# The normalized input of an FFN on eight cores: turned by VectorE from quarters brought by DMA, in place of TensorE transposes

**Profile.** The page is one execution under the profiler, slowest core; times in us unless marked ns, Lnnn a source line. Parts: engine busy times, 40 slices in busy tenths (PEclk is TensorE's granted clock), DMA queues, the critical chain, the costliest instruction groups (busy, mean ns, idle before and its releaser), DMA issues.

```text
span 1756.7 us, 25373 instructions; the slowest of 8 cores (1748.8 to 1756.7 us)
## 1 busy us (share of the span) xinstructions
PE 1719.7 (98%) x8704; PEld 763.9 (43%) x8704; DVE 986.6 (56%) x1531; ACT 572.7 (33%) x922; POOL 210.8 (12%) x188
## 2 busy tenths in 40 slices
PE   6999999999999999999998999999999999999998
PEld 3444444444444444444444443444444444444443
DVE  4733714516417337146153067877777777777775
ACT  2322223222222222222221145443534353534330
POOL 4000000000000000000011115222222222222000
PEclk9999999999999999999999999999999999999999
DMA  9992002002020020020277730112121212121213
GB/s 181 183 165 61 25 13 72 13 16 82 1 73 25 13 60 24 13 72 13 49 150 143 118 106 25 61 44 92 48 84 54 85 61 85 60 85 52 70 60 114
DMA packets 39390, 120.71 MB, mean 69 GB/s; under 512 B 4448, under 2 KB 12640, under 8 KB 36704
## 3 DMA queue, kind: packets, MB, share of 16 engines
q1 hardware_dynamic: 30048, 83.95, 14.2%
q0 software_dynamic: 9216, 35.14, 12.3%
HBM read 120.65 MB, written 33.55 MB: 88 GB/s over the span
## 4 chain that ended last, share of the span: by engine, by line
PE 95%; DMA 3%; ACT 1%; issue 0%; DVE 0%; POOL 0%; SPq 0%; ACTq 0%; DVEq 0%; POOLq 0%
PE ps L420 26%; PE ps L577 25%; PE ps L529 23%; PE ps L583 13%; PE ps L410 2%; PE ps L562 2%; DMA g<-gout 2%; DMA winT<-w_int 1%; PE ps L388 1%; PE ps L381 1%; PE ps L477 1%; PE ps L481 1%; PE ps L395 0%; PE ps L403 0%; DMA xh<-x 0%
## 5 line engine op out<-in xcount | busy, mean ns | idle before, releaser
L420 PE MATMUL ps<-xnT_s,Wi 128*128 128x512 bf16 x2048 | 457.1, 381 | 0.0
L577 PE MATMUL ps<-xnTB,W_in 128*128 128x512 bf16 x2048 | 453.6, 379 | 3.2 <-ACT gout L906 1.6
L529 PE MATMUL ps<-Wo,h 128*128 128x512 bf16 x2048 | 453.0, 380 | 0.0
L577 PEld LDWEIGHTS ps<-xnTB,W_in 128*128 128x128 bf16 x2048 | 194.6, 98 | 258.0 <-issue 33.0
L420 PEld LDWEIGHTS ps<-xnT_s,Wi 128*128 128x128 bf16 x2048 | 195.9, 98 | 253.9 <-issue 29.1
L529 PEld LDWEIGHTS ps<-Wo,h 128*128 128x128 bf16 x2048 | 198.9, 98 | 234.0 <-issue 3.4
L898 ACT ACTIVATE r<-ps 128x1024 bf16<-128x1024 f32 x128 | 131.1, 1025 | 319.8 <-PE ps L410 175.2
L583 PE MATMUL ps<-W_out,ybf 128*128 128x512 bf16 x1024 | 230.2, 379 | 0.0
L369 POOL COPY hcar<-hb 128x1 f32<-128x1 f32 x112 | 165.9, 1481 | 433.6 <-DVE hb L840 433.6
L728 DVE SCALAR_TENSOR_TENSOR v<-ps,w2r 128x1024 bf16<-128x1024 f32 x128 | 150.8, 1220 | 112.1 <-PE ps L410 112.1
L716 DVE TENSOR_TENSOR h<-r,w1r 128x1024 bf16<-128x1024 bf16 x128 | 87.6, 684 | 191.9 <-ACT r L898 191.8
(11 more groups left out here) (94 smaller groups left out, 845.2 us busy)
## 6 DMA issues: line engine op xcount, KB each, us to landing
xo<-x SPq DMA_DIRECT2D x32, 512.0 KB, 3.8
out<-xo SPq DMA_DIRECT2D x32, 512.0 KB, 2.7
xb<-x SPq DMA_DIRECT2D x28, 512.0 KB, 7.6
Wi<-wi POOLq DMA_DIRECT2D x16, 512.0 KB, 37.8
xnT<-xnT_s SPq DMA_DIRECT2D x8, 1024.0 KB, 7.6
Wo<-wo POOLq DMA_DIRECT2D x16, 512.0 KB, 81.5
g<-gout SPq DMA_DIRECT2D x16, 512.0 KB, 4.2
W_in<-w_in POOLq DMA_DIRECT2D x16, 512.0 KB, 7.7
```

What stands on the lines that cost most here:

```text
L420: mm = pe.matmul(bank(4 * (g % 2) + q), Wi[:, c:c + 128], xnT[:, kc * T:(kc + 1) * T], start=(opens and kc == 0), stop=(kc == KC - 1), ski ...
L529: mm = pe.matmul(bank(4 * half + b), h[:, fc * T + b * 128:fc * T + (b + 1) * 128], Wo[:, (32 * half + fc) * 512:(32 * half + fc + 1) * 51 ...
L577: mm = pe.matmul(bank(4 + j % 3), W_in[:, c:c + 128], xnTB[t % 2][:, kc * T:(kc + 1) * T], start=(kc == 0), stop=(kc == KC - 1))
```

**Starting point.**

| | us |
|---|---|
| time, median of 3 runs | 1760.23 |
| lowest, highest | 1759.99, 1760.84 |
| the profiled execution, its own time | 1758.33 |
| its span (slowest core; the others 1748.8 and up) | 1756.7 |
| TensorE matmuls busy | 1719.7 (98%) |
| VectorE busy | 986.6 (56%) |
| ScalarE busy | 572.7 (33%) |

**Reference program.**

```python
# x: (8, 4096, 1024)
xn = layernorm(x)                                   # over the 1024 features
# recurrent branch
xi, z = split(xn @ W_in)                            # 2 x 2048
proj = xi @ W_xp                                    # 1 + 64 + 64
delta = softplus(proj[..., :1])
B, C = proj[..., 1:65] @ W_B, proj[..., 65:] @ W_C
h = scan(h_t = exp(-exp(A_log) * delta) * h_(t-1) + B * xi)
s = ((C * h + D * xi) * silu(z)) @ W_out
# FFN branch: 4 experts that share Wi, Wo and differ by a rank-4 term; the two best by the gate
w = top2(softmax(xn @ Wg.T + bg))
low = xn @ A                                        # 4 experts x rank 4
f = sum_e w_e * (relu(xn @ Wi.T + low_e @ B_e) @ Wo.T)
out = x + s * silu(f)
```

**Patch.** From the second step on, TensorE transposes nothing. SyncE writes each normalized block to a DRAM buffer (`xq_d`), waits for the write, and reads it back in four transfers (`quarters`). The j-th of them brings columns 256j to 256j+255 of all 128 tokens to the partitions 32j to 32j+31, in runs of 256 bf16. One VectorE transpose in squares of 32x32 (`turn`) then writes the block into `xnT`. ScalarE's copies of these blocks go away. The order of the features over partitions and chunks differs by this, so the rows of the weights are permuted on the host, and the first step, which keeps its transposes, normalizes into the same order.

In SyncE's program the next two inputs of a step now stand behind `quarters` of earlier blocks. On VectorE the four turns stand behind the last group of the up projection.

```diff
+                def quarters(n):
+                    sp.wait_ge(s_xn, n + 1)
+                    if n - 2 >= NB:
+                        sp.wait_ge(s_tr, n - 1)
+                    sp.dma_start(out=xq_d[n % 2], in_=xnb[n % 2][:]).then_inc(s_xs[n % 2], 16)
+                    sp.wait_ge(s_xs[n % 2], 16 * ((n - NB) // 2 + 1))
+                    for j in range(4):
+                        sp.dma_start(out=xq[n % 2][32 * j:32 * j + 32, :].rearrange("r (a c) -> r a c", c=256),
+                                     in_=xq_d[n % 2][:, 256 * j:256 * j + 256].rearrange("(a r) c -> r a c", r=32)
+                                     ).then_inc(s_xq[n % 2], 16)
...
                 for t in range(NT):
-                    sp.wait_ge(s_xt, NB * (t + 1))
+                    if t == 0:
+                        sp.wait_ge(s_xt, NB)
+                    else:
+                        sp.wait_ge(s_tr, NB * (t + 1))
                     sp.dma_start(out=xnT_d[t], in_=xnT[:]).then_inc(s_xst, 16)
                     if t + 1 < NT:
                         for b in range(NB):
                             n = NB * (t + 1) + b
-                            if n - 2 >= NB:
+
+                            if b >= 2:
+                                quarters(n - 2)
+                            elif n - 2 >= NB:
                                 sp.wait_ge(s_xn, n - 1)
                             load_x(n)
+                        quarters(NB * (t + 2) - 2)
+                        quarters(NB * (t + 2) - 1)
...
                                 if not last:
-                                    if fc == AT_TR[0]:
+                                    if fc == AT_LOW:
                                         pe.wait_ge(s_v2, 16 * t + 16)
-                                        transposes(NB * (t + 1), 4)
-                                        transposes(NB * (t + 1) + 1, 5)
-                                    if fc == AT_TR[1]:
-                                        transposes(NB * (t + 1) + 2, 6)
-                                        transposes(NB * (t + 1) + 3, 7)
-                                    if fc == AT_LOW:
                                         low(t + 1, 4)
...
+                    xo_, xi_ = xnb[n % 2][:], src[:]
+                    if n < NB:
+
+                        xo_ = xnb[n % 2].rearrange("p (k j c) -> p j k c", j=4, c=32)
+                        xi_ = src.rearrange("p (j k c) -> p j k c", j=4, c=32)
...
+                def turn(n):
+
+                    t, b = divmod(n, NB)
+                    dve.wait_ge(s_xq[n % 2], 64 * ((n - NB) // 2 + 1))
+                    if b == 0:
+                        dve.wait_ge(s_xst, 16 * t)
+                        dve.wait_ge(s_upq, NG * t)
+                    dve.transpose(xnT.rearrange("p (k t) -> p k t", t=T)[:, :, b * 128:(b + 1) * 128]
+                                  .rearrange("p k (a r) -> p a k r", r=32),
+                                  xq[n % 2].rearrange("p (a k c) -> p a k c", a=4, c=32)).then_inc(s_tr, 1)
...
                     second(t, NG - 1)
                     if more:
                         norm(nxt + 2)
+                        turn(nxt)
                         norm(nxt + 3)
+                        turn(nxt + 1)
+                        turn(nxt + 2)
+                        turn(nxt + 3)
                         gate(t + 1, 5)
                         masked(t + 1, (0, 1))
...
                     if more:
-                        for b in range(NB):
-                            evict_xnT(nxt + b, 4 + b)
                         evict_low(t + 1, 4)
```

More of the change, by code:

```diff
@@ L31 @@
 AT_L2 = 4
-AT_TR = (12, 20)
 AT_LOW = 25
@@ L61, in build_program @@
     xnT_d = nc.dram_tensor("xnT", [NT, 128, KC * T], BF16, kind="Internal").ap()
+    xq_d = nc.dram_tensor("xq_d", [2, 128, DM], BF16, kind="Internal").ap()
     g_d = nc.dram_tensor("g", [S, DM], BF16, kind="Internal").ap()
@@ L124, in build_program @@
         xh = [at(f"xh{i}", DM, F32, r_h + 4096 * i) for i in range(NB)]
+        xq = [at(f"xq{i}", DM, BF16, r_ex + 4096 + 2048 * i) for i in range(2)]
         xnb = [at(f"xnb{i}", DM, BF16, r_xn + 2048 * i) for i in range(2)]
@@ L186, in build_program @@
         s_tr = sem("s_tr")
+        s_xs = [sem("s_xs0"), sem("s_xs1")]
+        s_xq = [sem("s_xq0"), sem("s_xq1")]
         s_xt = sem("s_xt")
@@ L336, in load_wint @@
                     pool.dma_start(out=winT[kc % 2][:], in_=wint_d[kc]).then_inc(s_wit[kc % 2], 16)
-                pool.wait_ge(s_tr, NB * NT)
+                pool.wait_ge(s_xs[0], 16 * (NB * (NT - 1) // 2))
+                pool.wait_ge(s_xs[1], 16 * (NB * (NT - 1) // 2))
                 pool.dma_start(out=Wxp[:], in_=wxp_d).then_inc(s_wxp, 16)
@@ L385, in low @@
                 def low(t, bk):
-                    pe.wait_ge(s_xt, NB * (t + 1))
+                    if t == 0:
+                        pe.wait_ge(s_xt, NB)
+                    else:
+                        pe.wait_ge(s_tr, NB * (t + 1))
                     for kc in range(KC):
@@ L642, in norm @@
                     dve.wait_ge(s_rs, n + 1)
-                    if n >= 2:
+                    if NB <= n - 2:
+                        dve.wait_ge(s_xs[n % 2], 16 * ((n - 2 - NB) // 2 + 1))
+                    elif n >= 2:
                         dve.wait_ge(s_tr, n - 1)
                     src = xh[n] if n < NB else xb[n % 2]
-                    dve.tensor_scalar(xnb[n % 2][:], src[:], mv[:, 2 * (n % NB):2 * (n % NB) + 1],
+                    xo_, xi_ = xnb[n % 2][:], src[:]
+                    if n < NB:
+                        xo_ = xnb[n % 2].rearrange("p (k j c) -> p j k c", j=4, c=32)
+                        xi_ = src.rearrange("p (j k c) -> p j k c", j=4, c=32)
+                    dve.tensor_scalar(xo_, xi_, mv[:, 2 * (n % NB):2 * (n % NB) + 1],
                                       rstd[:, n % NB:n % NB + 1],
                                       op0=ALU.subtract, op1=ALU.mult).then_inc(s_xn, 1)
+                def turn(n):
[7 more added lines that the diff above has]
+                                  xq[n % 2].rearrange("p (a k c) -> p a k c", a=4, c=32)).then_inc(s_tr, 1)
                 gc = [0]
@@ L862, in evict_xnT @@
                 def evict_xnT(n, bk):
-                    t, b = divmod(n, NB)
+                    b = n % NB
                     act.wait_ge(s_tr, n + 1)
-                    if t > 0:
-                        act.wait_ge(s_xst, 16 * t)
                     act.activation(xnT.rearrange("p (k t) -> p k t", t=T)[:, :, b * 128:(b + 1) * 128],
@@ L1006 @@
     Bm = np.asarray(L0_ffn_B, f32)
-    wi = c(np.asarray(L0_ffn_Wi, f32).T.reshape(KC, 128, 16, 256).transpose(2, 1, 0, 3)).reshape(16, 128, -1)
+    W_in = W_in.reshape(4, KC, 32, 2 * DI).transpose(1, 0, 2, 3).reshape(DM, 2 * DI)
+    Wi_T = np.asarray(L0_ffn_Wi, f32).T.reshape(4, KC, 32, FF).transpose(1, 0, 2, 3).reshape(DM, FF)
+    wi = c(Wi_T.reshape(KC, 128, 16, 256).transpose(2, 1, 0, 3)).reshape(16, 128, -1)
     wo = c(np.asarray(L0_ffn_Wo, f32).T.reshape(8, 4, 128, 2, 512).transpose(3, 0, 2, 1, 4)).reshape(16, 128, -1)
@@ L1023 @@
     a_cols[:, 16:16 + NE] = Wg.T
+    a_cols = a_cols.reshape(4, KC, 32, 128).transpose(1, 0, 2, 3).reshape(DM, 128)
     a_pad = c(a_cols.reshape(KC, 128, 128).transpose(1, 0, 2)).reshape(128, -1)
```

**Predicted.** The prediction took TensorE to bound the eight FFN steps: 1760.2 - 14.8 (transposes) + 9 (waits in six steady steps) + 22 (waits around the first step) = 1776 us, range 1748 to 1801.

**Outcome.** New time over old: 1.0208, so slower.

The kernel with the change takes 1797.55 us against 1760.11 us: 1.0208 of the time before, 95% interval 1.0191 to 1.0226. It is slower by 37 us: the direction was forecast, the size is more than twice the 16 us forecast. Ratios and ranges of times leave out executions in which some cores were granted a lower clock than the others. The profiled execution took 1797.36 us, its span is 1795.8 us.

What follows compares the result with a forecast made beforehand.

Steps and rivals of the forecast that it cites:

- The gain: Eight FFN steps: 28 blocks of transposes leave TensorE, fourteen pairs at 1.06 us, so 14.8 us saved.
- The steady steps: Later FFN steps: the transfer chain makes TensorE wait 0 to 3 us each, say 1.5, 9 us in six.
- The first step: First FFN step and the first product after: quarters among weight transfers make TensorE wait 15 to 35 us, say 22.
- The strongest case for the other side: Small pieces pass quickly between weight packets: first step loses 4 us, steady ones nothing, 1749 us; faster had chance 0.29.

**Why the prediction had the direction and missed the size.**

The main cause of the slowdown: in the first FFN step the write of each normalized block and its reading back in quarters meet the weight transfers that fill the transfer engines until about 130 us. TensorE stood there for 17.6 and 19.2 us, and the lower clock behind these waits (0.50 granted) cost 4.9 us more (16 matmuls took 5.62 and 6.52 us in place of 3.63). With the TensorE transposes kept for the second step alone, these waits were gone and the time fell from 1.0208 to 1.0021 of that before. That the weights make the chain slow there is read from the same chain in a later step, where a write lands in 2.1 us; no run took the weights out of the first step.

- The gain. The prediction had TensorE bound the FFN and put 28 blocks of transposes at 14.8 us. The mechanism held, the term was a little large. It took the gap between the starts of weight loads, 1.06 us for a pair of blocks. A load starts ahead of its product, by 0.22 us at one end of that gap and by 0.05 at the other. The products themselves, in the same stretch of the kernel before, give 0.89 us, from the start of the pair's transposes at 221.00 to the next product with Wo at 221.89, so 12.5 us for fourteen pairs. Whole steps agree: a step fell from 121.14 to 119.35 us, 1.79 us for two pairs.

```profile
221.00 1.06 PE L381 MATMUL ps<-idb,xnb 128*128 128x128 bf16 x16
...
221.89 7.07 PE L529 MATMUL ps<-Wo,h 128*128 128x512 bf16 x32
```

- The steady steps. The prediction put 0 to 3 us of waiting on a step, say 1.5, and 9 us on six of them. The 1.5 us was met in no step, and the total came out near by luck. On the slowest core five of the six steps waited for nothing: the chain of two norms, writes, reads and turns took 14.0 us, as estimated, and 14.1 us were at hand (the last sums ended at 258.09, the last turn at 272.05, and the weight load of the product that reads it began at 272.20). The sixth waited 9.2 us, and lost 1.5 more at the half clock, for a cause that the prediction did not see: GpSimd's release had been moved from the last transpose to the last write of a normalized block, so its transfers of Wxp and winT met the last quarters. With GpSimd's start put behind the last turn that wait fell to 0.2 us and the time by 7 us.
- The first step. The prediction had small pieces pass slowly between the weights, the next inputs queue behind them, and VectorE meet their statistics in order: 15 to 35 us of waiting, say 22. This is the step that failed: its mechanism was right, and the term was mis-sized. It cost 36.8 us of waits and 4.9 us at the half clock, 41.7 us in all; less the gain of 1.8 in that step this leaves the 40 us by which the next step's first product came later. The difference of 20 us is nearly all of the 21.5 us by which the forecast of 1776 us was short. Two things were left out. SyncE waits for each write to land, and no term stood for the writes in this step: a write of 128 pieces took 8.6 us beside the weights, and 27.1 us where a set of quarters and an input stood ahead of it on SyncE's queue, in place of 2.1 in a later step. And TensorE, once it had stood, ran its next matmuls at about half speed. The measured terms close the sum: 41.7 and 10.7 lost, 12.5 gained, so 39.9 us, and the span grew by 39.1.
- The Trainium skill, DMA: Bandwidth & Descriptors, section on queues, rings and completion order, says that each engine takes turns between the queues that have work for it. The trace fits with that: from 40 to 140 us the queue of SyncE got 8.5% of the engines' time beside 87.5% for GpSimd's, and a read of 64 KB took up to 20.0 us to its landing there, with 2.3 us the median of all. The turns themselves are not seen in it.
- How much of it is the number of pieces? With the same bytes in 128 pieces of 2 KB in place of 512 of 512 B the two waits fell from 36.8 to 19.2 us, but a new wait of 9.1 us at the next step's first product took half of that back, and the step's delay fell by 8.7 of 40.2 us. The rest stays with the serial chain on busy engines; no run took SyncE's wait for the write away, so what that wait alone costs is not shown. Nor is it only the order on the queue: with all inputs issued ahead of the quarters, the waits for inputs vanished and a wait of 32.55 us at the next step's first product took their place.
- The strongest case for the other side, in which small pieces pass quickly and the time is 1749 us, did not come about. With quarters kept out of the first step and away from GpSimd's late transfers, the kernel took 1748 to 1751 us, 0.9944 of the time before (0.9931 to 0.9957). That the two times agree is chance: the case had 14.8 us saved and 4 lost, this kernel saves 1.79 us in each of six steps and loses 1.8 to short waits. The transfers of the first step did not become quick; they were left out.

**What to carry to other kernels.**

A transfer priced from a quiet stage says nothing of the stage in which the weights load: price each new transfer, the write as well as the read, in the stage where it runs, for the first pass of a loop apart from the others, and look for every wait that the change releases earlier. Where an engine's program waits for a transfer to land before it issues the next one, add the landings up in series, and count what stands behind them on every engine that runs in order. A path that helps in the steady state may be left out of the one pass that is crowded: here that, with GpSimd's start put behind the last turn, made a loss of 2.1% a gain of 0.6%.

**What the runs showed of the hardware.**

- One VectorE transpose of 128x1024 bf16 in squares of 32x32, with strided input and output, took 1.24 us in all 28 cases (1236 to 1247 ns), which is 156 ns for each 128x128. The Trainium skill, VectorE: DVE Perf Modes, section on the three transpose paths, gives 311 ns for one 128x128; eight of them would be 2.5 us, an estimate from that figure. One instruction for all eight took half of that. No run here has a transpose of 128x128 on VectorE by itself.
- A write of 256 KB in 128 pieces landed in 2.1 us on quiet engines and in 8.6 us beside the weights, and in 27.1 us there behind a set of quarters and an input on the same queue.
- In the stretch with the wait of 9.2 us before the last step TensorE's granted clock was 0.62, and 0.52 over the eight matmuls behind it, which took 3.38 us in place of 1.89.
